# One sum with minimum over both banks of a step in a fused attention and expert layer

### What does this kernel compute?

```python
# x (4, 1024, 128); 16 heads of 8; 8 experts of 256, the best 2 of each token
xn = layernorm(x)
k, v, q = split(xn @ w_in)
scores = einsum('bhqd,bhkd->bhqk', q, k) / sqrt(8) + bias[h, key - query]   # bias: sum of 21 bumps
attn = einsum('bhqk,bhkd->bhqd', softmax(scores), v)
a, g = split(attn @ w_gate + b_gate)
out = x + a * sigmoid(g) + moe(xn)
```

### What was edited?

The two sums of a step, each over one bank, become one over both (128x1024), which writes the step's column of `negmax`. The reduction that joined the halves is gone, and so is its semaphore. TensorE waits once before the two matmuls of step k, for the sum of step k - 1, where each matmul waited for the sum over its own bank. The wait of VectorE for GpSimd's split of the head before last moves to the head's first sum.

```diff
--- before.py
+++ after.py
@@ -621,7 +621,6 @@
         z = sb("z", [P, Z_BUF, 2, 512])
         pT = sb("pT", [P, PT_BUF, 2, 512])
         biased_s = sb("biased_s", [P, 2, 512])
-        negmax2 = sb("negmax2", [P, 2, QT, 2])
         negmax = sb("negmax", [P, 2, QT])
         one_s = sb("one_s", [P, QT])
         m2 = sb("m2", [P, MPART, QT], BF16)
@@ -638,7 +637,6 @@
         s_mr = [sem(f"max_rows_loaded{i}") for i in range(ROWS)]
         s_s = sem("scores_done")
         s_m = sem("max_done")
-        s_mn = sem("max_of_halves")
         s_mp = sem("max_split_step")
         s_mt = sem("max_transposed")
         s_mc = sem("max_copied")
@@ -802,7 +800,7 @@
                 def split_max(h):
 
                     nm = negmax[:, h % 2, :]
-                    pool.wait_ge(s_mn, h + 1)
+                    pool.wait_ge(s_m, QT * (h + 1))
                     if h:
                         pool.wait_ge(s_mt, h)
                     nc.gpsimd.tensor_tensor(m2[:, 0, :], nm, one_s[:, :], ALU.mult).then_inc(s_mp, 1)
@@ -848,8 +846,8 @@
                     if t == 0:
                         pe.wait_ge(s_rl[h % ROWS], rows_count(h))
                     for n in range(2):
-                        if k:
-                            pe.wait_ge(s_m, 2 * k + n - 1)
+                        if k and n == 0:
+                            pe.wait_ge(s_m, k)
                         nc.tensor.matmul(ps[:, n, :], qs[0:KM, h % ROWS, t * P:(t + 1) * P],
                                          ks[0:KM, h % ROWS, n * 512:(n + 1) * 512],
                                          start=True, stop=True).then_inc(s_s, 1)
@@ -866,7 +864,7 @@
                         if k:
                             last = 2 * before(k) + n
                             if k == FOUR:
-                                pe.wait_ge(s_m, 2 * STEPS - 1 + n)
+                                pe.wait_ge(s_m, STEPS)
                             elif adders[last] == V:
                                 pe.wait_ge(s_da, by_vector[last])
                             else:
@@ -994,18 +992,13 @@
                 def add_max(k):
                     h, t = divmod(k, QT)
                     bias_there(dve, k)
-                    for n in range(2):
-                        off = t * P + n * 512
-                        dve.wait_ge(s_s, 2 * k + n + 1)
-                        nc.vector.tensor_tensor_reduce(
-                            biased_s[:, n, :], ps[:, n, :], bias[:, h % BIAS_BUF, off:off + 512], -1.0, HIGHEST,
-                            ALU.add, ALU.min, negmax2[:, h % 2, t, n:n + 1]).then_inc(s_m, 1)
-
-                def join_max(h):
-                    if h >= 2:
-                        dve.wait_ge(s_mp, SPLIT * (h - 2) + 2)
-                    dve.wait_ge(s_m, 2 * QT * (h + 1))
-                    nc.vector.tensor_reduce(negmax[:, h % 2, :], negmax2[:, h % 2, :, :], AX.X, ALU.min).then_inc(s_mn, 1)
+                    if t == 0 and h >= 2:
+                        dve.wait_ge(s_mp, SPLIT * (h - 1))
+                    dve.wait_ge(s_s, 2 * k + 2)
+                    nc.vector.tensor_tensor_reduce(
+                        biased_s[:, :, :].rearrange("p n c -> p (n c)"), ps[:, 0:2, :].rearrange("p n c -> p (n c)"),
+                        bias[:, h % BIAS_BUF, t * P:t * P + S], -1.0, HIGHEST,
+                        ALU.add, ALU.min, negmax[:, h % 2, t:t + 1]).then_inc(s_m, 1)
 
                 def add(i):
                     k, n = divmod(i, 2)
@@ -1038,8 +1031,6 @@
                         add(i)
                     if is_step(k) and k >= STEPS - LATE_MAX:
                         add_max(k)
-                    if (h := head_at(k, QT - 1)) is not None:
-                        join_max(h)
                     for u in units(SILU_AT, k):
                         gate_sigmoid(dve, u)
                     for u in units(TIMES_AT, k):
```

### What did one profiled run look like?

One profiled execution on the slowest core, in us unless ns is written; L12 is line 12 of the kernel. 1 busy time (PEld: TensorE's weight loads), 2 busy tenths in 40 slices (PEclk: granted clock), 3 DMA queues, 4 the chain that ended last, 5 costly groups with the idle time before them and its releaser, 6 DMA issues.

```text
span 199.4 us, 4615 instructions; the slowest of 8 cores (195.7 to 199.4 us)
## 1 busy us (share of the span) xinstructions
PE 172.6 (87%) x1573; PEld 88.1 (44%) x1573; DVE 164.7 (83%) x451; ACT 135.7 (68%) x213; POOL 140.2 (70%) x148
## 2 busy tenths in 40 slices
PE   4479958974962999999999999999999999979992
PEld 4344743543430344454544545444444434424662
DVE  5697876875690589999999999999899999999913
ACT  5795543411110388888988889888899999999911
POOL 8902959043950969898998999989989889982000
PEclk9957996799996699999999999999999999999998
DMA  4996249599998015344162432505336320000001
GB/s 104 253 270 230 70 89 300 69 182 209 301 187 236 24 21 175 34 158 154 41 188 31 162 124 72 179 27 176 90 111 181 112 84 5 0 4 0 3 0 54
DMA packets 10493, 23.48 MB, mean 118 GB/s; under 512 B 1496, under 2 KB 5372, under 8 KB 10342
## 3 DMA queue, kind: packets, MB, share of 16 engines
q1 hardware_dynamic: 10470, 23.19, 43.0%
HBM read 21.26 MB, written 1.65 MB: 115 GB/s over the span
## 4 chain that ended last, share of the span: by engine, by line
PE 47%; DMA 14%; DVE 11%; POOL 4%; issue 3%; SPq 2%; ACT 2%; POOLq 0%; DVEq 0%; ACTq 0%
PE ps L890 12%; PE ps L875 12%; PE ps L853 8%; DVE biased_s L1000 7%; DMA qs<-mT 6%; DMA comb_all<-comb_rows 5%; PE ps L272 4%; POOL z L820 4%; DMA k_parts<-parts_k 3%; DVE z L1017 2%; PE ps L222 2%; PE ps L223 2%; PE ps L221 2%; PE ps L903 1%; PE ps L937 1%
## 5 line engine op out<-in xcount | busy, mean ns | idle before, releaser
L820 POOL TENSOR_TENSOR z<-st,bias 128x512 f32<-128x512 f32 x70 | 88.6, 1282 | 14.0 <-ACT st L1088 13.2
L1000 DVE CUSTOM_DVE_ANT_0 biased_s<-ps,bias 128x512 f32<-128x512 f32 x128 | 82.8, 685 | 17.7 <-PE ps L853 13.9
L1095 ACT ACTIVATE pT<-z 128x1024 f32<-128x1024 f32 x64 | 67.2, 1060 | 0.4 <-DVE z L1017 0.2
L1088 ACT COPY st<-ps 128x512 f32<-128x512 f32 x70 | 39.4, 584 | 21.1 <-PE ps L875 20.3
L853 PE MATMUL ps<-ks,qs 126*128 126x512 bf16 x128 | 42.7, 395 | 2.9 <-DVE negmax L1000 1.9
L875 PE MATMUL ps<-qs,ks 128*128 128x512 bf16 (+1 forms) x128 | 39.6, 391 | 6.2 <-DMA qs<-mT 5.5
L890 PE MATMUL ps<-pT,vu 128*32 128x128 f32 x1024 | 41.0, 278 | 0.0
L1017 DVE TENSOR_TENSOR z<-ps,bias 128x512 f32<-128x512 f32 x58 | 38.7, 686 | 1.0 <-PE ps L875 1.0
L890 PEld LDWEIGHTS ps<-pT,vu 128*32 128x32 f32 x1024 | 24.2, 109 | 16.5 <-issue 13.7
L264 POOL TENSOR_TENSOR y<-yu,comb_all 128x512 f32<-128x512 f32 x16 | 20.3, 1277 | 12.8 <-DMA comb_all<-comb_rows 12.8
L853 PEld LDWEIGHTS ps<-ks,qs 126*128 126x128 bf16 x128 | 11.4, 100 | 32.6 <-DVE negmax L1000 18.9
(11 more groups left out here) (121 smaller groups left out, 160.6 us busy)
## 6 DMA issues: line engine op xcount, KB each, us to landing
bias<-bias_rel SPq DMA_DIRECT2D x16, 704.0 KB, 5.8
ks<-k_parts SPq DMA_DIRECT2D x15, 144.0 KB
bias<-w1T SPq DMA_DIRECT2D x4, 512.0 KB, 8.5
comb_all<-comb_rows SPq DMA_DIRECT2D x8, 256.0 KB, 11.0
qs<-q_parts SPq DMA_DIRECT2D x15, 72.0 KB
w2s<-w2T SPq DMA_DIRECT2D x1, 1024.0 KB, 9.1
k_parts<-parts_k SPq DMA_DIRECT2D x1, 768.0 KB, 5.6
x_keys<-x_k SPq DMA_DIRECT2D x2, 256.0 KB, 5.8
```

The source lines that it names most:

```text
L820: nc.gpsimd.tensor_tensor(z[:, k % Z_BUF, n, :], st[:, at % ST_BUF, :], bias[:, (k // QT) % BIAS_BUF, off:off + Q], ALU.add).then_inc(s_ga, 1)
L1000: nc.vector.tensor_tensor_reduce(biased_s[:, n, :], ps[:, n, :], bias[:, h % BIAS_BUF, off:off + 512], -1.0, HIGHEST, ALU.add, ALU.min, ne ...
L1088: nc.scalar.copy(st[:, at % ST_BUF, :], ps[:, key_bank(i // 2) + i % 2, :]).then_inc(s_mvd, 1)
L1095: nc.scalar.activation(pT[:, k % PT_BUF, :, :], z[:, k % Z_BUF, :, :], ACT.Exp).then_inc(s_e, 1)
```

### How fast was the old version?

| | us |
|---|---|
| median of 3 runs | 201.83 (201.53 to 202.4) |
| the profiled execution | 201.15 |
| its span (slowest core; the cores 195.7 to 199.4) | 199.4 |
| TensorE matmuls busy | 172.6 (87%) |
| VectorE busy | 164.7 (83%) |
| ScalarE busy | 135.7 (68%) |
| GpSimd busy | 140.2 (70%) |
| sums with minimum (L1000), 128 of 685 ns | 82.8 |
| VectorE's additions of the second pass (L1017), 58 of 686 ns | 38.7 |

### What was expected?

VectorE sets the pace with TensorE close behind, and the wide sum's round trip between them holds steps to about 1.92 us. 201.8 + 3.5 + 2.9 + 1.5, less a little for slack, gives 208 us; range 203.5 to 212.

### Did it help?

The kernel now needs 3.6% more time.

The kernel after the change takes 208.64 us (median of 4 runs, 207.67 to 210.49) against 201.68 us for the kernel before (4 runs, 201.05 to 202.4). The ratio is 1.0355 with a 95% interval of 1.0274 to 1.0436, so the change makes the kernel 3.5% slower.

A forecast was written before the change was run, and what follows sets the result against it.

The forecast's parts named there:

- The bound of a step: Loop steps: wide sum 1.22 us, TensorE's wake 0.06, two matmuls 0.60, VectorE's start 0.04; no step under about 1.92 us.
- The saving on VectorE: Sums: 1024 columns take about 1.14 us in place of 1.22, 5 us over 64, plus some 2 us of 16 joins.
- Late steps: Late in the kernel: 21 steps of 1.90 and 1.67 us rise to 1.92 and a little, losing 3.5 us.
- Middle steps: Where TensorE also runs the feed-forward: one step per head goes from 1.56 to 1.92 us, 2.9 us over 8 heads.
- The first ten steps: Start of the loop, at a lower clock: these steps lose perhaps 1.5 us.
- The total: Whole kernel: 201.8 + 3.5 + 2.9 + 1.5 us, less a little, gives 208 us; chance of slower 0.85.
- slack elsewhere: Outside the lengthened steps: takes up a little of the summed loss, with no size given.
- The way to the other side: Nearly every step: other work covers the 0.70 us, the 7 us saved count almost whole, about 196 us; chance of faster 0.09.

### Why was the prediction right?

The main cause, outright: the wide sum reads both banks in one instruction, so TensorE may refill neither until it has ended, and the sum may not start until both are full. With just these two waits put into the kernel before, its two narrow sums kept, the time rose from 200.8 to 212.0 us, more than the change's own rise from 201.7 to 208.6 us. Over steps 11 to 62 of the loop's 64, in which the granted clock was 1.00, these waits cost 8.9 us and the change 6.5 us.

- **The bound of a step.** It was put at 1.92 us: 1.22 us for the sum to its end, 0.06 us for TensorE's wake, 0.60 us for two matmuls, 0.04 us for VectorE's start. The changed kernel's read-outs are 1.94 us apart in the last stretch of the loop, and the gap ahead of a sum with nothing beside it is 0.70 us. The sum of the terms held. The same rule gave 2.00 us for narrow sums with both waits and 1.79 us with one wait alone; measured were 2.01 us, and 1.80 and 1.79 us.
- **The saving on VectorE.** 0.08 us per step was expected of the wider instruction and 0.07 us measured (two narrow sums 1.22 us, a wide one 1.15 us). The 16 instructions that joined the halves were put at 2 us; before the change the next pass starts 0.07 us after one of them, so they are 1.1 us. VectorE's busy time fell by 3.9 us between the two profiles, and its idle time ahead of the sums rose by 9.3 us. The saving is real and lies where it buys nothing. The Trainium skill, VectorE: DVE Perf Modes, in its section on SBUF-source operations, says that SBUF's latency is paid between instructions, so a large tile pays it once. The direction agrees with the 0.07 us here.
- **Late steps.** 21 steps without feed-forward were to lose 3.5 us; 20 of them lost 3.9 us (38.3 to 42.2 us, mean of the cores). The difference held, the levels did not: two windows of 10 us had given 1.90 and 1.67 us per step before, some 1.79 us, and the bound of 1.92 "and a little" makes 1.95 us after. Over all 20 steps it was 1.92 us before and 2.11 us after. Both were put too low by some 0.15 us, which the subtraction hides.
- **Middle steps.** One step in four, the one in which TensorE has no feed-forward matmuls, was to go from 1.56 to 1.92 us, 2.9 us in all. It went to 1.93 us, the other three stayed within 0.02 us of 2.26, 2.41 and 2.26 us, and 32 steps lost 2.6 us.
- **The first ten steps: this term was wrong.** They were put at 1.5 us and lost next to nothing: 37.8 us for eleven steps in both kernels, where single cores differ by up to 4.6 us. With both waits and narrow sums it was 36.5 us, so the waits don't lengthen this stretch. It has 3.4 us per step, far over the bound of 1.92 us. On the slowest core's chain two DMA transfers (the experts' weights of each token, then the maxima beside the queries) make 22.1 of 38.8 us before and 20.2 of 37.7 us after, and TensorE runs gate, up and down matmuls between the scores of two steps. A round trip of 0.7 us fits under that. The error was not to hold the length of these steps against the bound, as was done for the other two stretches.
- **The total: two errors cancelled.** The three terms are 7.9 us, and 208 us is only 6.2 us over the 201.8 us before, so some 1.7 us were taken off for slack elsewhere, with no reading behind them. Neither these nor the 1.5 us of the first steps were there. That they nearly cancel is luck. The measured rise of 7.0 us is the two right terms (6.5 us) and parts that no term had: in the mean span, 0.8 us after the last sum (see below) and 0.45 us ahead of the first, where the cores of one kernel start up to 3 us apart.
- **The way to the other side.** A full VectorE queue was to hide the round trip, for 196 us. It doesn't: in three steps of four VectorE has one addition in the gap, which fills 0.53 of 0.70 us, and in the fourth it has none outside of the feed-forward's stretch. Nor was there that much to win. With the first pass's matmuls left out and no sum waiting for TensorE, two narrow sums took 195.9 us and one wide sum 195.6 us. That pair was expected to differ by 2 to 6 us and did not: in the steps with feed-forward GpSimd is busy 19.8 of 20 us, and 32 steps gained only 1.2 us, while the 20 steps behind them lost 0.7 us, for a reason that stays open.

Each half of the handshake alone costs much less than both. With only TensorE waiting for both sums the kernel took 204.4 us, with only VectorE waiting for both matmuls 206.2 us, beside 200.8 us before. Part of the 206.2 us is the clock behind the loop, see below. In either, one matmul of 0.2 us leaves the loop: from the end of the sums to the next sum 0.48 us pass, and an addition of 0.53 us covers it. Together they pass what the addition covers. The Trainium skill, PSUM — Partial Sum Buffer, in the section on bank collisions, says to guard PSUM by the bank and quadrant, or more simply by the bank, so a matmul may not follow the sum into the part of a bank that has been read; no run here tries it. The Trainium skill, Perfetto Trace Analysis, section Optimizing Tensor Performance, has matmul groups rotate through banks so that the reading of one overlaps the matmuls of the next. The 204.4, 206.2 and 212.0 us are this kernel's price for giving up that rotation by one side, by the other, and by both, the last two with the clock's share in them.

What stays open: whether the wide sum would gain with a second pair of banks wasn't tried (all eight are in use). VectorE's wait alone costs 1.8 us more than TensorE's with loops of nearly equal length; in the profiled executions this lies after the last sum (25.2 against 22.4 us on the slowest cores, at a clock of 0.83 against 0.98 over the last 20 us), and why the clock fell is not settled.

### What carries over to other kernels?

The instruction over two banks saved one fixed cost (0.07 us here) and took away the two banks' turns. Before such a merge, add up the round trip, which is the end of the reader, the wake of the writer, all its matmuls and the start of the reader (0.70 us here), and hold it against the other work that the reader has in that gap, step by step and not on average. Hold the bound of a step against the measured length in each stretch as well: where steps were longer for another reason, here the first eleven at 3.4 us each, the merge cost nothing that shows.

### What did the runs show of the hardware that was not expected?

The granted clock of TensorE fell to its lower level in the last part of the kernel on some cores. From the windows over the last 20 us of each core's span: before the change all eight cores have 0.96 to 1.00; after it cores 3, 5 and 7 have 0.83 and the others 0.99 or 1.00. The slowest core of the kernel after:

```profile
190.00:195.00 5.00, 5.00 (x84) 1.00 0.01 3
195.00:206.90 11.90, 8.63 (x48) 0.71 0.07 22
194.00:196.00 2.00, 2.00 (x36) 1.00 0.00 0
196.00:198.00 2.00, 2.00 (x7) 0.73 0.00 0
198.00:200.00 2.00, 2.00 (x9) 0.50 0.00 0
200.00:202.00 2.00, 2.00 (x12) 0.50 0.00 0
```

The columns are length, TensorE busy (records), clock, DMA share and GB/s. The full level is 1.00 (2.4 GHz) and the lower one 0.5 (1.2 GHz). TensorE is busy without a gap before the clock falls, between 196 and 198 us, and also after it; the idle 3.3 us of the last 11.9 come behind the matmuls. The same sixteen matmuls near the end, after the change at the lower level and before it at the full one:

```profile
200.01 3.62 PE L986 MATMUL ps<-wg,attnT 128*128 128x128 f32 x16
```

```profile
193.85 2.02 PE L988 MATMUL ps<-wg,attnT 128*128 128x128 f32 x16
```

On the five cores at full clock some 22.1 us pass from the last sum to the end, on these three 25.1 to 25.2 us, so the fall costs near 3 us on a core, and it is the whole of the 0.8 us by which the mean of this part grew. As these three have their last sum at 180.3 to 181.8 us and others as late as 184.0 us, it moves the slowest core by less than 1 us (206.9 against 206.1 us). Six cores had such a fall with both waits and narrow sums, four with VectorE's wait alone, none with TensorE's wait alone. Whether the change has to do with it is open.

And the records of VectorE: a sum of 128x512 is recorded as 0.69 us, but the next pass starts after 0.61 us; for 128x1024 it is 1.23 and 1.15 us. The steps' arithmetic comes out only with the distance of the starts, while the wait of the other engine counts from the end of the read-out.
